# Transposing the normalised x tiles with SBUF-to-SBUF transfers instead of TensorE and a VectorE copy

### What does this kernel compute?

```python
xn = _layernorm(x)                                  # over 1024 channels
# attention: 16 query heads share one key head and one value head, width 64
y = _layernorm(xn)
q = y @ w_q.T; k, v = split(y @ w_kv.T)
s = _layernorm(softmax(causal(q k^T)) @ v @ w_out.T)
# feed-forward on xn: inputs, weights and h are quantised to FP4 in blocks of 16
g = silu(fp4_linear(silu(fp4_linear(xn, w_gate)) * fp4_linear(xn, w_up), w_down))
return x + s * g
```

### Which lines change?

The four tiles of set 0 are still transposed by TensorE and copied by VectorE. For sets 1 to 7, 28 tiles, the NT jobs are gone: SyncE issues one transposing transfer from `xnl_t` to `xnlT` for each tile. It waits until the tile is normalised and until the last QP job and the V job of the set before have read `xnlT`. The next tile but one is normalised only when that transfer has landed, and K, V and QP jobs wait for the transfers. In the plan a transposing transfer counts 6 us from the normalisation of its tile, and it stands on the SyncE queue ahead of the load of x tile t+2.

```diff
     def set_jobs(s):
-        js = [("NT", 4 * s + i) for i in range(4)] + [("K", s), ("V", s)]
+        js = [("NT", i) for i in range(4)] if s == 0 else []
+        js += [("K", s), ("V", s)]
...
-            return job_at("ev", "NT", 4 * j[1] + 3) <= t
+            if j[1] > 0:
+                return max(at("nt", 4 * j[1] + i) for i in range(4)) <= t
+            return job_at("ev", "NT", 3) <= t
...
-        if nap < NT and at("A", nap) <= t and job_at("pe", "NT", nap - 2) <= t:
+        if nap < NT and at("A", nap) <= t and (
+                job_at("pe", "NT", nap - 2) if nap < 6 else at("nt", nap - 2)) <= t and (
+                job_at("pe", "QP", nap // 4 - 1, 7) <= t):
             ve.append(("ap", nap))
             done[("ap", nap)] = t + 1.
+            spev.append((t + .9, ("nt", nap)))
+            done[("nt", nap)] = t + 6.
             if nap + 2 < NT:
                 spev.append((t + 1., ("x", nap + 2)))
...
+        d_nt = [sem("d_nt%d" % i) for i in range(4)]
...
+            def transpose_x(t):
+
+                sp.wait_ge(ap_ve, t + 1)
+                sp.wait_ge(bg_pe, job_of[("QP", t // 4 - 1, 7)] + 1)
+                sp.wait_ge(bg_pe, job_of[("V", t // 4 - 1)] + 1)
+                sp.dma_start_transpose(out=xnlT[:, :, sl(t % 4)],
+                                       in_=xnl_t[:, t % 2, :]).then_inc(d_nt[t % 4], 16)
...
-                if t >= 2:
+                if t >= 6:
+                    ve.wait_ge(d_nt[(t - 2) % 4], 16 * ((t - 2) // 4))
+                elif t >= 2:
                     ve.wait_ge(bg_pe, job_of[("NT", t - 2)] + 1)
...
                 if job[0] in ("K", "QP"):
-                    pe.wait_ge(bg_ve, job_of[("NT", 4 * job[1] + 3)] + 1)
+                    if job[1] == 0:
+                        pe.wait_ge(bg_ve, job_of[("NT", 3)] + 1)
+                    for b in range(4 if job[1] > 0 else 0):
+                        pe.wait_ge(d_nt[b], 16 * job[1])
```

More of the change, by code:

```diff
@@ L821, in _ @@
                     load_w(it[1])
+                elif it[0] == "nt":
+                    transpose_x(it[1])
                 elif it[0] == "q":
```

### What did one profiled run look like?

One profiled execution on the slowest core, in us unless ns is written; L12 is line 12 of the kernel. 1 busy time (PEld: TensorE's weight loads), 2 busy tenths in 40 slices (PEclk: granted clock), 3 DMA queues, 4 the chain that ended last, 5 costly groups with the idle time before them and its releaser, 6 DMA issues.

```text
span 2399.1 us, 40420 instructions; the slowest of 8 cores (2380.5 to 2399.1 us)
## 1 busy us (share of the span) xinstructions
PE 2233.0 (93%) x12168; PEld 913.5 (38%) x12168; DVE 2092.6 (87%) x2622; ACT 1503.6 (63%) x1822; POOL 4.2 (0%) x20
## 2 busy tenths in 40 slices
PE   3889999999999999998998878999999999999996
PEld 2333333333333333332322223444444444444442
DVE  7688899989989999989999937988988988988895
ACT  0547788889999999998999962333333333333332
POOL 0000000000000000000000000000000000000000
PEclk9889999999999999999999999999999999999998
DMA  7432323232323222245223335333333343333332
GB/s 199 128 72 63 89 59 101 82 80 77 92 85 85 79 78 83 82 107 156 86 75 88 98 101 166 86 77 89 90 79 87 91 89 98 86 86 77 88 81 71
DMA packets 227983, 221.31 MB, mean 92 GB/s; under 512 B 170432, under 2 KB 171456, under 8 KB 226624
## 3 DMA queue, kind: packets, MB, share of 16 engines
q1 hardware_dynamic: 227328, 218.69, 34.5%
q10 hardware_dynamic: 448, 0.03, 0.0%
HBM read 138.45 MB, written 48.50 MB: 78 GB/s over the span
## 4 chain that ended last, share of the span: by engine, by line
PE 55%; DVE 15%; issue 12%; DMA 10%; ACT 5%; SPq 1%; DVEq 0%; POOL 0%; ACTq 0%; POOLq 0%
PE ps_o L1643 10%; PE ps_o L1591 7%; PE ps_o L1535 6%; PE ps_o L1593 5%; DMA rb<-rr_s 4%; ACT expb L1391 4%; PE ps_a L1574 4%; PE ps_b L1574 4%; PE ps_a L1614 3%; PE ps_a L1617 3%; PE ps_b L1617 3%; PE ps_b L1614 3%; DMA rr_s<-rr 3%; PE ps_o L1617 2%; PE ps_o L1614 2%
## 5 line engine op out<-in xcount | busy, mean ns | idle before, releaser
L1391 ACT ACTIVATE expb<-ps_a,nbias 128x1024 bf16<-128x1024 f32 x576 | 618.1, 1073 | 102.1 <-PE ps_o L1593 38.5
L1391 ACT ACTIVATE expb<-ps_b,nbias 128x1024 bf16<-128x1024 f32 (+1 forms) x576 | 590.8, 1026 | 42.0 <-PE ps_b L1574 17.0
L1591 PE MATMUL ps_o<-expb,VhX 128*128 128x512 bf16 (+3 forms) x1152 | 428.3, 373 | 21.5 <-DVE U L1072 20.1
L1593 PE MATMUL ps_o<-expb,VhX 128*128 128x512 bf16 (+3 forms) x1152 | 418.9, 366 | 0.0
L1643 PE MATMUL ps_o<-wd_sb,hqT 128*128 128x512 bf16 x1408 | 311.0, 381 | 17.8 <-DMA hqT<-hq 17.6
L1574 PE MATMUL ps_a<-QT,KT 64*128 64x512 bf16 (+1 forms) x1152 | 220.5, 377 | 20.6 <-ACT expb L1391 12.0
L1574 PE MATMUL ps_b<-QT,KT 64*128 64x512 bf16 (+2 forms) x1152 | 212.4, 363 | 18.1 <-ACT expb L1391 11.4
L1643 PEld LDWEIGHTS ps_o<-wd_sb,hqT 128*128 128x128 bf16 x1408 | 137.8, 98 | 183.3 <-issue 22.3
L1614 PE MATMUL ps_a<-wg_sb,xqF 128*128 128x512 bf16 x512 | 195.3, 381 | 6.5 <-ACT hu L1432 6.4
L1591 PEld LDWEIGHTS ps_o<-expb,VhX 128*128 128x128 bf16 x1152 | 111.9, 97 | 219.9 <-issue 203.1
L1617 PE MATMUL ps_a<-wu_sb,xqF 128*128 128x512 bf16 x512 | 195.1, 381 | 0.0
(11 more groups left out here) (134 smaller groups left out, 3257.6 us busy)
## 6 DMA issues: line engine op xcount, KB each, us to landing
x_t<-L_attn_x SPq DMA_DIRECT2D x32, 512.0 KB, 5.2
rb<-rr_s SPq DMA_DIRECT2D x128, 128.0 KB, 4.0
xr<-L_attn_x SPq DMA_DIRECT2D x32, 512.0 KB, 4.4
out<-g_sb SPq DMA_DIRECT2D x32, 512.0 KB, 3.0
qv<-L_ffn_w_gate SPq DMA_DIRECT2D x22, 512.0 KB, 4.1
qv<-L_ffn_w_up SPq DMA_DIRECT2D x22, 512.0 KB, 5.4
qv<-L_attn_x SPq DMA_DIRECT2D x22, 512.0 KB, 5.0
s_s<-st_s SPq DMA_DIRECT2D x32, 256.0 KB, 2.5
```

Source lines behind the costliest of these rows:

```text
L1391: ac.activation(expb[:, e % NB, :, j0:512], simp[:, :, j0:512], AF.Exp, bias=nbias[:, s % 2, w:w + 1]).then_inc(ex_ac, 1)
L1591: pe.matmul(ao0[:, j0:512], VhX[:, k, 0:128], expb[:, e % NB, 0, j0:512], start=(k == 0), stop=(k == kvmax - 1), skip_group_check=True)
L1593: pe.matmul(ao1[:, j0:512], VhX[:, k, 64:192], expb[:, e % NB, 1, j0:512], start=(k == 0), stop=(k == kvmax - 1), skip_group_check=True).t ...
```

### What were the times without the change?

| | before |
|---|---|
| time, median of 3 runs | 2406.24 us (2404.2 to 2408.4) |
| the profiled execution's own time | 2400.64 us |
| its span, slowest core | 2399.1 us |
| spans of the 8 cores | 2380.5 to 2399.1 us |
| TensorE matmul busy | 2233.0 us (93%) |
| VectorE busy | 2092.6 us (87%) |
| ScalarE busy | 1503.6 us (63%) |
| the queue of the SyncE transfers, share of the 16 DMA engines | 34.5% |

### What did the forecast say?

It took the late attention phase as bound by nearly full TensorE and VectorE, with ScalarE close behind. From 2406.24 us it took 10 us for removed work and added 3 us for the changeover: about 2399 us, range 2384 to 2420 us.

### Did it help?

Change in run time: +1.8%.

The change makes the kernel slower: 2454.18 us (median of 4 runs, 2446.72 to 2478.93) against 2407.32 us for the kernel before (4 runs). The ratio is 1.0176, with a 95% interval of 1.0139 to 1.0212. That is about 42 us; the prediction said 2399 us.

The account below looks back on a forecast made before the run.

Parts of the forecast that it names:

- Removed work: Late attention phase: transposes and copies taken off TensorE and VectorE shorten it by at most about 12.6 us, 10 us counted.
- Added transfers: Attention phase, sets 2 to 7: latency of the transposing transfers is hidden behind a whole set's softmax, so no cost.
- late x load: SyncE queue: the x load behind each transposing transfer starts later by that transfer's issue, 1.387 us; no cost counted.
- The changeover to set 1: Early attention phase: two dependent transfers in a row replace eight transposes and a copy, costing up to about 5 us, 3 counted.
- The way to end slower: SyncE queue blocked, VectorE stands at a later tile's normalisation: 14 stalls of about 2 us, about 2424 us; slower had 0.28.

### Why was the prediction wrong?

**The main cause.** The change cost 1.8%, about 42 us, chiefly because the order of work was made anew around transfers that share one in-order queue, and it came out bad in two places. First, 26 of the 28 transposing transfers were put straight ahead of the load of an x tile, so VectorE waited 38.0 us for x tiles instead of 15.8 us (median of the cores). Second, an output projection job slipped behind the next set's projections, so one head pair took 53.7 us instead of 18.0 us to be normalised and the queue stood still for 20.2 us. With both mended, and all 28 transfers kept, the kernel took 1.0047 times the time of before (1.0004 to 1.0090) instead of 1.0176. Mended alone, the queue order gave 1.0102 and the projection job 1.0133.

**Removed work: up to 12.6 us of TensorE off the end, 10 us counted.** This step failed: nothing came off the end. With the transposes and copies taken out and no transfer in their place, in the old order of work, the kernel took 1.0010 times the time of before (0.9981 to 1.0039), which leaves room for a gain of 4.6 us at most. The prediction read three engines at 95 to 97% as a phase that shrinks with the work. But VectorE then waited 24.2 us more for x tiles and reciprocals (slowest cores, and the medians of the cores alike), against 19.2 us of copies saved. What was freed turned into waiting for transfers that did not come sooner. That the fixed order holds the rest is argued, not shown.

**Added transfers: hidden in the late sets.** Half right. TensorE waited only 0.4 us for transposed tiles. But the step looked at who reads the transposed tile, not at who stands behind it on the queue. Idle transposing transfers at that place, in the kernel before and waited for by nobody, cost 0.8% (1.0049 to 1.0112). The prediction had named this late x load, and gave it no price. It was put at nothing without a reason.

**The changeover to set 1: 3 us.** The term was far too small: sets 0 and 1 together grew by 19.3 us (80.2 to 88.2 and 87.5 to 98.8). In the same order without the transfers they grew by 7.9 us, so about 11 us of it come with the transfers. Nor was it the reason that the prediction gave, two dependent transfers in a row: VectorE waited 0.0 us at the normalisation for an earlier one (median of the cores).

**The way to end slower: VectorE stands at a later tile's normalisation, 28 us.** The side was right, the place and the size were not: that wait measured 0.0 us in the changed kernel, and the 18 us net that it was priced at are less than half of the 42 us lost. VectorE stood at the statistics of an x tile, waiting for its load, and the long stand of the queue had to do with an output projection.

**What no step held.** The prediction treated the change as one of operations, though its diff changes the conditions by which the plan is made, and so every list. With the transfers left out, the new order with its removed work was at 1.0032 (0.9989 to 1.0075), and the old order with the transfers at 1.0035 (1.0002 to 1.0067); each is close to before, and only together are they at 1.0176, so the costs don't add. In the new order VectorE waited 18.0 us for x tiles without the transfers and 38.0 us with them.

**What stays open.** Taking only the new condition off the normalisation left the ratio at 1.0155 (1.0046 to 1.0264), and that condition alone, put into the kernel before, cost 0.8%. There VectorE's wait for reciprocals rose from 37.2 to 51.1 us; what in that order makes them late was not followed up. The share of each of the two places is known only roughly, as the intervals of the single mends overlap that of the changed kernel.

### What carries over to other kernels?

Where the order of work is made by a planner, a change of one operation changes all lists: compare the lists before the durations, and look for jobs that slipped across a buffer's reuse. A transfer on an in-order queue is priced by what stands behind it, not only by who waits for its data. Busy shares of 95% on several engines do not show that removed work comes off the end, when the engine may only wait longer for its next transfer.

### What did the runs show of the hardware?

A transposing transfer of a 128 x 1024 bf16 tile from SBUF to SBUF is dearer for its neighbours than its size tells. It held the issuing queue 1.226 us, and up to 3.274 us, where the load of a 512 KB x tile held it 0.511 us, and 0.344 us in the kernel before (medians, slowest cores). The profile pages give the time of the main queue's packets. The changed kernel, then the same order without the transfers, core 7 of both:

```profile
span 2446.9 us, 40189 instructions; the slowest of 8 cores (2417.2 to 2446.9 us)
...
q1 hardware_dynamic: 256896, 226.03, 37.4%
```

```profile
span 2416.8 us, 39820 instructions; the slowest of 8 cores (2411.3 to 2416.8 us)
...
q1 hardware_dynamic: 227328, 218.69, 34.7%
```

37.4% of 2446.9 less 34.7% of 2416.8 are 76.5 us of all 16 DMA engines for 28 transfers and 29568 packets. But core 7 is the highest of the changed kernel's cores. The medians of the 8 cores are 886.3 and 840.9 us, a difference of 45.4 us: 1.6 us for each 0.262 MB, about 160 GB/s. With idle transposing transfers added to the kernel before the median rose by 49.4 us, 1.8 us for each. Other transfers ran beside them, so their packets' waiting for one another is in these times. The Trainium skill ("DMA: Bandwidth & Descriptors", section "Latency and other measured facts") gives a transposing transfer 261 GB/s where the middle dimension isn't contiguous, by which, as an estimate, one of these would take 1.0 us. The packets here took 1.6 to 1.8 us, and the measurement decides.
